# Transposing graph edges as fp32 words of two bf16 values each, in a graph attention layer

### What does this kernel compute?

```python
h = jnp.maximum(_layernorm(x, axis=-1), 0.0)
wh1 = h @ a[:D, :]
wh2 = h @ a[D:, :]
e = wh1 + wh2.T
e = jnp.where(e > 0, e, ALPHA * e)              # ALPHA = 0.2
scores = jnp.where(adj > 0, e, MASK_VAL)        # MASK_VAL = -9e15
attention = jax.nn.softmax(scores, axis=1)
h_prime = attention @ h
return x + jax.nn.relu(h_prime)
```

### What was edited?

The bytes of `edges` and of `turned` stay, but both are declared as fp32, with a bf16 view of each. A transpose now takes 128 x 128 fp32 words, each of two neighbouring bf16 edges, with the fp32 identity, and there are 8 per group instead of 16. In the transposed words two chunks lie interleaved, so ScalarE writes its mask with a step of 2 elements and the products read their weights from `split` with a step of 2. VectorE's two comparisons read and write whole buffers as before.

```diff
--- before.py
+++ after.py
@@ -34,6 +34,7 @@
 ROWS = TILES * P
 QUAD = 4
 QCOLS = QUAD * P
+PAIRS = QUAD // 2
 SPAN = 10.0
 SLOTS = 8
 DRAIN_AT = 2
@@ -74,7 +75,8 @@
             return ctx.enter_context(nc.semaphore(name))
 
 
-        turned = ctx.enter_context(nc.psum_tensor("turned", [P, TURN_RING, QUAD * ROWS], BF16))
+        turned_f = ctx.enter_context(nc.psum_tensor("turned", [P, TURN_RING, QUAD * ROWS // 2], F32))
+        turned = turned_f[:].rearrange("p r n -> p (r n)").bitcast(BF16).rearrange("p (r n) -> p r n", r=TURN_RING)
         acc = ctx.enter_context(nc.psum_tensor("acc", [P, TILES, 512], F32))
         h_psum = acc[:, TILES - 1, 4 * W:4 * W + D]
         s_psum = acc[:, TILES - 1, 0:P].bitcast(BF16)
@@ -94,7 +96,9 @@
         h_sum = sb("h_sum", [D])
         zero_w = sb("zero_w", [P], BF16)
         zero_v = sb("zero_v", [W], BF16)
-        edges = sb("edges", [SLOTS, TILES, QCOLS], BF16)
+        edges_f = sb("edges", [SLOTS, TILES, QCOLS // 2])
+        edges = edges_f[:].rearrange("p s t n -> p (s t n)").bitcast(BF16).rearrange(
+            "p (s t n) -> p s t n", s=SLOTS, t=TILES)
         side = sb("side", [SIDE_RING, QUAD * ROWS], BF16)
         split = sb("split", [SPLIT_RING, 2, QUAD * ROWS], BF16)
         sums = sb("sums", [TILES, 4, W])
@@ -212,6 +216,11 @@
 
             return s_row[:, g * GCOLS:(g + 1) * GCOLS], row_psum[:, g % 2 * GCOLS:(g % 2 + 1) * GCOLS]
 
+        def chunk_cols(c, k=None):
+
+            first = c // 2 * 2 * ROWS + c % 2 + (0 if k is None else 2 * k * P)
+            return slice(first, first + 2 * (ROWS if k is None else P) - 1, 2)
+
         def wait_s_row(eng, upto):
 
             for e, sem_e in s_row_ready.items():
@@ -625,7 +634,7 @@
                             act.wait_ge(split_done, q - SIDE_RING + 1)
                         for c in range(QUAD):
                             chunk = it * BODY + g * QUAD + c
-                            ins = act.activation(side[:, r, c * ROWS:(c + 1) * ROWS], s_block[:, k],
+                            ins = act.activation(side[:, r, chunk_cols(c)], s_block[:, k],
                                                  ACT.Relu, bias=t_big[:, chunk:chunk + 1], scale=BIG)
                         ins.then_inc(side_done, 1)
                         if g == drain_at:
@@ -681,10 +690,10 @@
             def turn(b, it, g):
 
                 pe.wait_ge(slot_in[g], (b * ITERS + it + 1) * 16)
-                for c in range(QUAD):
+                for d in range(PAIRS):
                     for k in range(TILES):
-                        o = c * ROWS + k * P
-                        ins = pe.transpose(turned[:, g % TURN_RING, o:o + P], edges[:, g, k, c::QUAD], ident_b[:])
+                        o = d * ROWS + k * P
+                        ins = pe.transpose(turned_f[:, g % TURN_RING, o:o + P], edges_f[:, g, k, d::PAIRS], ident[:])
                 ins.then_inc(turn_done, 1)
 
             def add(b, it, g, last_quad):
@@ -694,9 +703,9 @@
 
                         pe.wait_ge(drained, b * TILES + k + 1)
                     for c in range(QUAD):
-                        chunk, o = it * BODY + g * QUAD + c, c * ROWS + k * P
+                        chunk, cols = it * BODY + g * QUAD + c, chunk_cols(c, k)
                         for m, val in ((0, val1), (1, val2)):
-                            ins = pe.matmul(acc[:, k, m * 2 * W:(m + 1) * 2 * W], split[:, g % SPLIT_RING, m, o:o + P],
+                            ins = pe.matmul(acc[:, k, m * 2 * W:(m + 1) * 2 * W], split[:, g % SPLIT_RING, m, cols],
                                             val[:, chunk, :], start=it == 0 and g == 0 and c == 0 and m == 0,
                                             stop=last_quad and c == QUAD - 1, skip_group_check=True)
                     if last_quad and k < TILES - 1:
```

### What does the profiler show before the change?

The page is one execution under the profiler, slowest core; times in us unless marked ns, Lnnn a source line. Parts: engine busy times, 40 slices in busy tenths (PEclk is TensorE's granted clock), DMA queues, the critical chain, the costliest instruction groups (busy, mean ns, idle before and its releaser), DMA issues.

```text
span 783.1 us, 29517 instructions
## 1 busy us (share of the span) xinstructions
PE 730.0 (93%) x12420; PEld 713.9 (91%) x12420; DVE 701.3 (90%) x645; ACT 686.3 (88%) x1129; POOL 333.6 (43%) x386
## 2 busy tenths in 40 slices
PE   1069989999999999999999999999999999999996
PEld 1035989999999999999999999999999999999996
DVE  5977989999999998999999998999999998999897
ACT  2329968999899898989899998989898999989891
POOL 4638864333344434343333444343333444343420
PEclk9999989999999999999999999999999999999999
DMA  9900798999999999999999999999999999999990
GB/s 219 159 8 1 112 154 142 202 209 198 202 196 202 196 202 194 197 201 204 206 193 202 196 201 196 202 196 199 203 201 203 195 203 195 203 194 197 202 193 23
DMA packets 142045, 140.99 MB, mean 180 GB/s; under 512 B 4672, under 2 KB 142016, under 8 KB 142016
## 3 DMA queue, kind: packets, MB, share of 16 engines
q0 software_dynamic: 135168, 134.23, 105.5%
q1 hardware_dynamic: 6848, 6.36, 2.9%
HBM read 272.70 MB, written 2.10 MB: 351 GB/s over the span
## 4 chain that ended last, share of the span: by engine, by line
PE 91%; DVE 5%; DMA 2%; issue 1%; SPq 0%; ACT 0%; DVEq 0%
PE acc L699 59%; PE turned L687 29%; PE acc L743 2%; DMA h<-in_x 2%; PE acc L745 2%; DVE var L801 1%; DVE side L806 1%; DVE s_raw L816 1%; DVE split L872 0%; DVE split L870 0%; DVE s L818 0%; DVE s_parts L820 0%; DVE mean L795 0%; DVE h L797 0%; DVE var L902 0%
## 5 line engine op out<-in xcount | busy, mean ns | idle before, releaser
L628 ACT ACTIVATE side<-s_block,t_big 128x512 bf16<-128x512 f32 x1024 | 631.7, 710 | 0.0
L699 PE MATMUL acc<-val,split 128*128 128x130 f16 x8192 | 509.7, 220 | 0.0
L699 PEld LDWEIGHTS acc<-val,split 128*128 128x128 bf16 x8192 | 478.1, 97 | 0.0
L870 DVE TENSOR_TENSOR split<-turned,side 128x2048 bf16<-128x2048 f16 x256 | 313.0, 1223 | 47.9 <-PE turned L687 43.1
L872 DVE TENSOR_TENSOR split<-turned,split 128x2048 bf16<-128x2048 f16 x256 | 313.4, 1224 | 8.8
L687 PE MATMUL turned<-ident_b,edges 128*128 128x128 bf16 x4096 | 273.7, 221 | 19.1 <-DMA edges<-in_adj 14.2
L441 POOL DMA_DIRECT2D edges<-in_adj x256 | 191.2, 750 | 199.4 <-PE turned L687 172.5
L687 PEld LDWEIGHTS turned<-ident_b,edges 128*128 128x128 bf16 x4096 | 246.2, 114 | 19.6 <-issue 14.7
L454 POOL TENSOR_TENSOR sums<-sums,coef 128x1040 f32<-128x1040 f32 x15 | 28.9, 1924 | 94.8 <-ACT sums L646 94.8
L464 POOL TENSOR_TENSOR fill<-h_sum,lone 128x256 f32<-128x256 f32 x15 | 9.1, 608 | 105.5 <-DVE inv L891 105.5
L646 ACT ACTIVATE sums<-acc 128x260 f32<-128x260 f32 x60 | 23.3, 388 | 30.6 <-PE acc L699 27.6
(11 more groups left out here) (102 smaller groups left out, 192.5 us busy)
## 6 DMA issues: line engine op xcount, KB each, us to landing
edges<-in_adj POOLq DMA_DIRECT2D x256, 512.0 KB, 12.3
x_block<-in_x SPq DMA_DIRECT2D x16, 128.0 KB, 6.7
out<-y SPq DMA_DIRECT2D x16, 128.0 KB, 6.1
h<-in_x SPq DMA_DIRECT2D x2, 512.0 KB, 4.0
h<-in_x SPq DMA_DIRECT2D x1, 1024.0 KB, 12.3
a_b<-in_L_gnn_a SPq DMA_DIRECT2D x1, 64.0 KB, 12.7
```

The source lines that it names most:

```text
L628: ins = act.activation(side[:, r, c * ROWS:(c + 1) * ROWS], s_block[:, k], ACT.Relu, bias=t_big[:, chunk:chunk + 1], scale=BIG)
L699: ins = pe.matmul(acc[:, k, m * 2 * W:(m + 1) * 2 * W], split[:, g % SPLIT_RING, m, o:o + P], val[:, chunk, :], start=it == 0 and g == 0 a ...
L870: v.tensor_tensor(split[:, r, 1], edge, side[:, g % SIDE_RING], ALU.is_gt).then_inc(neg_done, 1)
```

### What were the times without the change?

| | kernel before |
|---|---|
| time, median of 3 runs | 784.63 us |
| span of the profiled execution | 783.1 us |
| TensorE matmuls busy | 730.0 us (93%) |
| TensorE weight loads busy | 713.9 us (91%) |
| VectorE busy | 701.3 us (90%) |
| ScalarE busy | 686.3 us (88%) |
| GpSimd busy | 333.6 us (43%) |
| chain that ended last, by line | products L699 59%, transposes L687 29% |
| mean granted TensorE clock | 0.993 of full speed |
| DMA rate, first of 40 slices / steady slices | 219 / 193 to 206 GB/s |

### What did the forecast say?

TensorE bounds the kernel at 2.71 us per group, ScalarE 4% behind; 8 fp32 transposes replacing 16 shrink the 690 us steady part by at most 28 us, to 757 us, or leave about 782; predicted 758 us, range 746 to 806.

### What happened to the run time?

The edit cost 8.1% of the run time.

The changed kernel takes 848.58 us (median of 4 runs, 847.9 to 848.84) against 784.56 us for the kernel before in the same comparison: ratio 1.0814, 95% interval 1.0795 to 1.0834, so 64.0 us slower.

What follows compares the result with a forecast made beforehand.

Steps and rivals of the forecast that it cites:

- ScalarE would take over after a gain of 4%: Steady stretch: TensorE busy 100 of 100 us, ScalarE 95.94, so cheaper transposes gain at most 4.06%, 28 us.
- to write with a step of 2 at the old price: ScalarE's mask writes: a step of 2 was expected to add no time.
- The price of an fp32 transpose: TensorE, 8 per group: between 0.056 us (group 2.27 us) and 0.11 us (8 take 0.88 us, near 782 us).
- the cheaper case: TensorE: fp32 transposes nearer the bf16 56 ns, ScalarE or nearly ScalarE the limit; at 56 ns, 757 us.
- The rival named for a slower kernel: TensorE: each fp32 transpose costs 190 ns, 0.63 us more per group, near 945 us; any slowdown over 0.3%: chance 0.34.
- The products' weights read with a step of 2: TensorE's 32 products per group: stepped weight reads expected to lose nothing, as transposes already load with a step of 4.
- VectorE's comparisons: VectorE, busy 91.64 of 100 us: its work was expected to stay unchanged.
- 4% more of it: DMA: has to deliver about 4% more than its steady 200 GB/s; the first slice shows 219.

### Why was the prediction wrong?

The forecast was 758 us, faster than before; measured are 848.58 us against 784.56.

**The bottleneck was read rightly.** The forecast began from TensorE as the only engine without idle time and ScalarE right behind it (100 and 95.94 us busy of 100), and said that ScalarE would take over after a gain of 4%. It did take over, for another reason: its own work grew.

**The step that failed: ScalarE was expected "to write with a step of 2 at the old price".** This was assumed without a row, for the engine that was next in line with 4% to spare. One mask of 512 bf16 elements went from 0.616 to 0.718 us, the four of a group from 2.46 to 2.87 us, while the whole group had taken 2.70. With drains and copies ScalarE needed 95.94 / 37.0 = 2.59 us of every group before and all of the 2.97 us after, 0.37 more before rounding (the masks 0.41 more, its other work 0.04 less). The slack of 0.11 us to TensorE took up part of the 0.37, and the other 0.26 us on each of 256 groups are the loss. This is the main cause of the measured outcome, and it was shown by itself: with the stepped masks alone put into the kernel before, it took 846.55 us against 784.05, so 62.5 us more, where the whole change cost 64.0. The changed kernel with only its masks written without a step took 813.25 us. The 2 us between 846.55 and 848.58 are not explained by any run.

**The price of an fp32 transpose was mis-sized.** The forecast took something between 0.056 and 0.11 us for one; for its 758 us, with ScalarE as the limit, one may cost at most (2.59 - 1.82) / 8 = 0.096 us beside products of 1.82 us. Measured are 0.12 us between the starts of their loads, each load 210 ns long against 114 for bf16, and 1.02 us for the eight against 0.89 us for the sixteen before. Half as many transposes are no saving when each takes more than twice as long. The nearest row was there: the only two fp32 weight loads of the kernel before, 0.11 us apart. They already meant no saving (8 x 0.11 = 0.88 us), and the forecast quoted them and then gave the cheaper case more weight. They were not transposes, though, but the two loads of one matmul in the source, of weights without a step and 190 ns long. With this cost alone (masks not stepped) the kernel was 29.2 us slower, so the change would have lost even with free steps. TensorE: Matmul & The Clock Gate in the Trainium skill, section "Weight-path perf modes — Fast Weight Load (FWL) and DoubleRow", says that the fast weight load is used for 128 weights of a type other than fp32. The load durations of these traces agree with it, 210 ns in fp32 against 114 in bf16.

**Losses on two engines did not add.** Masks alone cost 62.5 us, the transposes 29.2, both together 64.0. Both engines work beside each other, and the slower one sets the pace: ScalarE's 2.97 us per group cover TensorE's 2.84. Looking at either alone can therefore mislead: while the masks are stepped, the transposes look almost free (848.58 us with fp32 ones, 846.55 with bf16 ones).

**The rival named for a slower kernel was not what happened.** It had each fp32 transpose cost its full load of 190 ns, for 945 us. The loads did hide in part behind one another (0.12 us apart at a length of 0.21), and the slower time came mostly from ScalarE.

**What held.** The products' weights read with a step of 2 cost nothing: alone, 784.94 us, ratio 1.0004 (0.9989 to 1.002), loads 98 ns. VectorE's comparisons stayed at 1224 ns each. DMA was not put to the test: the forecast wanted 4% more of it, and the slower kernel drew less, 183 GB/s in the steady stretch instead of 200.

### What carries over to other kernels?

Before a layout is changed to spare the busiest engine, price the new access patterns on every engine that writes or reads the layout, first of all on the one that is next in line: here 4% of slack on ScalarE stood against a write that became 17% dearer. A step in TensorE's weights (2 bf16 elements) was free, the same step in ScalarE's output was not, so here one engine's tolerance said nothing about another's. Count a transpose by what one costs in its type, not by how many there are: here an fp32 one cost over two bf16 ones (1.02 us for 8 against 0.89 for 16).

### What did the runs show of the hardware that was not expected?

ScalarE's bf16 output of 512 elements per partition, by step: 0.616 us with none, 0.718 with a step of 2 elements (4 bytes), 1.148 with a step of 4 (8 bytes). The step of 4 was run once, and it shows in all its masks. The first masks, with DMA idle, show nearly the same: 0.62, 0.72 and 1.17 us. SBUF — State Buffer in the Trainium skill, section "Door 1: The DMA port swizzle (why `[64,N]` ≈ `[32,N]`)", gives lines of 16 bytes in which two accesses are enough for full bandwidth, and calls a stride of up to 8 bf16 elements free. Steps of 2 and 4 elements leave four and two accesses to a line and should be free by that rule; for ScalarE's writes they are not, and the measurement decides.

Eight fp32 transposes of 128 x 128 start 0.12 us apart. The kernel before has two fp32 loads 0.11 us apart, whose matmuls stream 64 columns instead of 128. The matmuls of these loads in its trace:

```profile
L710 PE MATMUL acc<-h_part,ones 128*128 128x64 f32 x2 | 0.4, 274 | 0.0
```

That could point to the weight load, and not to the columns streamed, as what spaces them. But both belong to one matmul in the source (`add_h_parts` issues it once, and the trace shows two loads and two matmuls), while each fp32 transpose shows one load and one matmul (2048 for 256 x 8). What a column costs may differ between the two, so the nearly equal spacing may be chance. The step is not parted either: the transposes, fp32 and bf16 alike, load elements 8 bytes apart, and no run loaded the edges without one. The two fp32 loads without one took 190 ns against the 210 of the transposes. So it stays open what spaces the fp32 transposes, as does what in ScalarE's write path makes the step dear.
